# Attention kernel: row maxima sent into the row by DMA, the fold in mid-unit, additions and maxima alternating on VectorE

## The diff under test

The maxima no longer pass TensorE and ScalarE: four DMAs a query group move the columns of `nm` (128 values each) straight into the row, and `row_in` counts 64 a group instead of 16. VectorE waits for the older row before it writes `nm`. In a unit TensorE runs the two maximum products right behind the scores, ahead of the products with v; in a unit with a fold, the fold follows the products with v, then come projections and transpositions of v, and the maximum products are last. VectorE sums the probabilities one unit later than before, and alternates: addition, maximum, addition, maximum; the division behind the fold comes after the first addition of the fold's own unit.

```diff
--- before.py
+++ after.py
@@ -44,7 +44,7 @@
 BANK_MX = [4, 5]
 BANK_PV = 6
 BANK_ACC = 7
-BANK_FOLD, BANK_TURN_MAX = BANK_MX
+BANK_FOLD = BANK_MX[0]
 
 
 
@@ -178,8 +178,7 @@
         rs = sb("rs", [P, 2, W])
         o_st = sb("o_st", [P, 2, 4, DH])
         nm4 = sb("nm4", [P, 2, 4, NT])
-        nm = sb("nm", [P, 2, 4])
-        nm_t = sb("nm_t", [4, 2, P], F32R)
+        nm = sb("nm", [P, 2, 4], F32R)
         rden = sb("rden", [P, 4])
         carrier = sb("carrier", [P, 1])
         ident = sb("ident", [P, P])
@@ -231,7 +230,7 @@
         v_full, vt_ready, turn_full, v_hi, v_lo = sem("v_full"), sem("vt_ready"), sem("turn_full"), sem("v_hi"), sem("v_lo")
 
         mx_full, mx_free = sem("mx_full"), [sem("mx_free0"), sem("mx_free1")]
-        nm_ready, nm_full, nm_t_ready = sem("nm_ready"), sem("nm_full"), sem("nm_t_ready")
+        nm_ready = sem("nm_ready")
         row_in = [sem(f"row_in{q}") for q in range(NT)]
 
         s_ready, e_ready, ph_ready, pl_ready = sem("s_ready"), sem("e_ready"), sem("ph_ready"), sem("pl_ready")
@@ -285,9 +284,11 @@
 
             def max_row(h, s, q):
 
-                sp.wait_ge(nm_t_ready, h * NT + q + 1)
-                sp.dma_start(q_lm[s][DH:DH + 1, q * W:(q + 1) * W].bitcast(F32).rearrange("o (a b) -> o a b", a=4),
-                             nm_t[:, q % 2, :].bitcast(F32)).then_inc(row_in[q], 16)
+                sp.wait_ge(nm_ready, h * NT + q + 1)
+                with nc.allow_non_contiguous_dma(reason="columns of maxima into a row"):
+                    for i in range(4):
+                        k = q * W + i * P
+                        sp.dma_start(q_lm[s][DH:DH + 1, k:k + P].bitcast(F32), nm[:, q % 2, i:i + 1].bitcast(F32)).then_inc(row_in[q], 16)
 
             def store_heads(b, b_h, h, q):
                 sp.wait_ge(o_ready, h * NT + q + 1)
@@ -490,12 +491,6 @@
                 src = ps[:, bank, :].rearrange("p (t c) -> p t c", c=P)[:, :, s * DH:(s + 1) * DH]
                 nc.scalar.activation(v_hl[:, s, t * 4:(t + 1) * 4, 0:DH], src, ACT.Copy).then_inc(v_hi, 1)
 
-            def max_columns(h, q, bank=BANK_TURN_MAX):
-                act.wait_ge(nm_full, h * NT + (q + 1))
-
-                act.wait_ge(row_in[(q + 2) % NT], h * 16 if q < 2 else h * 16 + 16)
-                nc.scalar.activation(nm_t[:, q % 2, :], ps[0:4, bank, 0:P], ACT.Copy).then_inc(nm_t_ready, 1)
-
             def take_output(slot, q):
 
                 act.wait_ge(pv_done, slot.units + (q + 1) * UPB)
@@ -515,10 +510,6 @@
                     v_rows(slot.pair + 1, t)
                 if u - 1 in V_TURN[slot.odd] and slot.has_next:
                     v_halves(slot.h + 1, 1 - s, V_TURN[slot.odd][u - 1], slot.units)
-                if u - 1 in NM_TURN:
-                    ahead, q = divmod(NM_TURN[u - 1], NT)
-                    if not ahead or slot.has_next:
-                        max_columns(slot.h + ahead, q)
                 if u == SPLIT_QK and slot.has_pair:
                     split_qk(slot.h + 2)
                 if u == SPLIT_V and slot.has_pair and not slot.odd:
@@ -615,7 +606,6 @@
                 for t in range(NT):
                     v_halves(b * HEADS, 0, t, b * (HEADS * UNITS), bank=t)
                 act.wait_ge(rows_set, (b + 1) * 4)
-                max_columns(b * HEADS, 0, bank=BANK_ACC)
                 split_qk(b * HEADS + 1)
                 for slot, u in opening(b):
                     unit(slot, u)
@@ -681,6 +671,7 @@
                 if step == 4 * NT - 1:
                     for parity in range(2):
                         dve.wait_ge(mx_free[parity], half + (n + 2 - parity) // 2)
+                    dve.wait_ge(row_in[(q + 2) % NT], h * 64 if q < 2 else h * 64 + 64)
                     nc.vector.tensor_reduce(nm[:, q % 2, :], nm4[:, q % 2, :, :], op=ALU.min, axis=AX.X).then_inc(nm_ready, 1)
 
             def sum_block(slot, u, i):
@@ -806,12 +797,6 @@
             def unit(slot, u):
                 s = slot.odd
 
-                if u - 1 in FOLD and not (slot.first and u - 1 == LAG):
-                    q = FOLD[u - 1]
-                    if q < 0:
-                        take_fold(slot.h - 1, NT - 1, slot.stores - 16 * NT // 2)
-                    else:
-                        take_fold(slot.h, q, slot.stores, direct=not slot.has_next)
                 t = ended(QK_PROJ, u)
                 if t is not None and slot.has_next:
                     qk_remainders(slot.h + 1, 1 - s, t)
@@ -822,10 +807,19 @@
                 if u == SPLIT_V and slot.has_pair and not slot.odd:
                     split_v(slot.pair + 1)
 
+                steps = max_steps(slot, u)
                 for i in range(2):
-                    sum_block(slot, u, i)
-                for i, (ahead, q, step) in enumerate(max_steps(slot, u)):
-                    reduce_max(slot.h + ahead, q, step, slot.mx, slot.mx_half, 2 * u + i)
+                    if u or not slot.first:
+                        sum_block(slot, u - 1, i)
+                    if i == 0 and u in FOLD and not (slot.first and u == LAG):
+                        q = FOLD[u]
+                        if q < 0:
+                            take_fold(slot.h - 1, NT - 1, slot.stores - 16 * NT // 2)
+                        else:
+                            take_fold(slot.h, q, slot.stores, direct=not slot.has_next)
+                    if steps:
+                        ahead, q, step = steps[i]
+                        reduce_max(slot.h + ahead, q, step, slot.mx, slot.mx_half, 2 * u + i)
 
             dve.wait_ge(par_in, 80)
             dve.wait_ge(const_ready, 1)
@@ -916,6 +910,8 @@
                     if not slot.has_next:
                         beside_last(b, u)
 
+                for i in range(2):
+                    sum_block(Slot(b + 1, 0, 0), -1, i)
                 output_norm(b, 2)
                 take_fold(b * HEADS + (HEADS - 1), NT - 1, 0, direct=True, bank=BANK_ACC)
                 for half in range(2):
@@ -999,10 +995,6 @@
                 nc.tensor.matmul(ps[:, BANK_MX[n % 2], :], q_hh[s][:, qs:qs + P], k_hl[s][:, kc * W:(kc + 1) * W],
                                  start=True, stop=True).then_inc(mx_full, 1)
 
-            def turn_max(h, q, bank=BANK_TURN_MAX):
-                pe.wait_ge(nm_ready, h * NT + (q + 1))
-                nc.tensor.matmul(ps[0:4, bank, 0:P], nm[:, q % 2, :], ident[:, :], start=True, stop=True).then_inc(nm_full, 1)
-
             def fold_output(slot, q, bank=BANK_FOLD):
 
 
@@ -1038,7 +1030,7 @@
                 q, j = divmod(u, UPB)
                 s = slot.odd
                 if j == 0:
-                    pe.wait_ge(row_in[q], slot.h * 16 + 16)
+                    pe.wait_ge(row_in[q], slot.h * 64 + 64)
                 w = slice(q * W, (q + 1) * W)
                 for i in range(2):
                     n = 2 * u + i
@@ -1054,14 +1046,13 @@
             def unit(slot, u):
                 s = slot.odd
                 scores(slot, u)
+                if not folds(slot, u):
+                    maxima(slot, u)
                 if u >= LAG or not slot.first:
                     probs_times_v(slot, u - LAG)
-                for i, (ahead, q, step) in enumerate(max_steps(slot, u)):
-                    if i == 0 and folds(slot, u - 1):
-                        pe.wait_ge(o_ready, slot.h * NT + (FOLD[u - 1] + 1))
-                    if i == 1 and turns_max(slot, u - 1):
-                        pe.wait_ge(nm_t_ready, slot.h * NT + (NM_TURN[u - 1] + 1))
-                    scores_for_max(slot.h + ahead, s ^ ahead, q, step, slot.mx_half, 2 * u + i)
+                if folds(slot, u):
+                    pe.wait_ge(mx_free[0], slot.mx_half + steps_before(slot, u))
+                    fold_output(slot, FOLD[u])
                 if u in QK_PROJ and slot.has_next:
                     t, part, parts = QK_PROJ[u]
                     if u == 0:
@@ -1091,25 +1082,22 @@
                     else:
                         pe.wait_ge(vt_ready, slot.pair * NT + 2 * NT)
                     turn_v(slot.h + 1, slot.pair + slot.odd, t)
-                if turns_max(slot, u):
-                    ahead, q = divmod(NM_TURN[u], NT)
-                    pe.wait_ge(mx_free[1], slot.mx_half + steps_done(slot, u))
-                    turn_max(slot.h + ahead, q)
                 if folds(slot, u):
-                    pe.wait_ge(mx_free[0], slot.mx_half + steps_done(slot, u))
-                    fold_output(slot, FOLD[u])
+                    maxima(slot, u)
+
+            def maxima(slot, u):
+                for i, (ahead, q, step) in enumerate(max_steps(slot, u)):
+                    if i == 0 and folds(slot, u):
+                        pe.wait_ge(o_ready, slot.h * NT + (FOLD[u] + 1))
+                    scores_for_max(slot.h + ahead, slot.odd ^ ahead, q, step, slot.mx_half, 2 * u + i)
 
             def folds(slot, u):
 
                 return u in FOLD and not (slot.first and u == LAG)
 
-            def turns_max(slot, u):
-
```

(10 more changed lines are left out.)

## The computation

```python
xp = jnp.transpose(_gn(x), (0, 2, 3, 1))              # group norm, channels last
xn = _layernorm(xp, gamma1, beta1)
q, k, v = jnp.split(xn @ w_qkv + b_qkv, 3, axis=-1)   # then split into 8 heads
scores = jnp.einsum('bhqd,bhkd->bhqk', q, k) * 64 ** -0.5
attn = jax.nn.softmax(scores, axis=-1)
o = jnp.einsum('bhqk,bhkd->bhqd', attn, v)            # heads joined again
o = _layernorm(o, gamma2, beta2) @ w_out + b_out + xn
return x + jnp.transpose(o, (0, 3, 1, 2))
```

## Where the time went without the edit

| | before |
|---|---|
| time, median of three (lowest, highest) | 4443.39 us (4437.94, 4444.24) |
| profiled execution: time, span | 4433.3 us, 4431.6 us |
| TensorE (PE) busy, matmuls | 3857.3 us, 87%, 16,688 |
| VectorE (DVE) busy | 3476.2 us, 78% |
| ScalarE (ACT) busy | 2733.5 us, 62% |
| GpSimd (POOL) busy | 2635.2 us, 59% |
| mean granted clock of TensorE | 0.95 |

### Profiler output for the unedited kernel

How to read it: one execution, slowest core, us unless ns; L and a number is a source line. 1 busy time by engine, 2 the same in 40 slices (tenths; PEclk the granted TensorE clock), 3 DMA queues, 4 the chain that set the end, 5 groups by cost and what they waited for, 6 DMA issues and landing times.

```text
span 4431.6 us, 65667 instructions
## 1 busy us (share of the span) xinstructions
PE 3857.3 (87%) x16688; PEld 2948.2 (67%) x16688; DVE 3476.2 (78%) x5614; ACT 2733.5 (62%) x4101; POOL 2635.2 (59%) x1100
## 2 busy tenths in 40 slices
PE   5898988988789898998878989899887998989888
PEld 3676766766566676776656767676665776767666
DVE  6877877887777777778787777778878877777785
ACT  2666666666366666666636666667654666666664
POOL 4566666664456666666446666666635665666662
PEclk8999999998899999999889999999998999999998
DMA  2000000011300000001220000000122000000012
GB/s 93 18 18 20 16 16 18 18 50 65 105 19 17 21 18 19 18 13 50 79 91 19 18 19 18 20 17 15 56 88 74 20 14 21 18 19 18 15 55 67
DMA packets 173092, 151.86 MB, mean 34 GB/s; under 512 B 110736, under 2 KB 127632, under 8 KB 170640
## 3 DMA queue, kind: packets, MB, share of 16 engines
q1 hardware_dynamic: 172688, 147.15, 11.7%
HBM read 65.05 MB, written 48.23 MB: 26 GB/s over the span
## 4 chain that ended last, share of the span: by engine, by line
PE 48%; DVE 24%; issue 17%; ACT 6%; POOL 2%; DVEq 1%; DMA 1%; ACTq 0%; POOLq 0%; SPq 0%
PE ps L979 10%; DVE nm L679 10%; DVE ps L696 6%; PE ps L1051 6%; PE ps L999 5%; PE ps L1032 5%; PE ps L1052 5%; PE ps L1033 5%; ACT probs L531 4%; PE ps L1015 4%; PE ps L1016 2%; POOL pl L410 1%; PE ps L1004 1%; DVE ps L700 1%; PE ps L1159 1%
## 5 line engine op out<-in xcount | busy, mean ns | idle before, releaser
L410 POOL TENSOR_TENSOR pl<-probs,ph 128x1024 fp32r<-128x1024 f32 x1024 | 2438.1, 2391 | 1445.1 <-ACT ph L535 1438.7
L531 ACT ACTIVATE probs<-ps 128x512 f32<-128x512 f32 x2048 | 1112.6, 593 | 585.2 <-PE ps L1052 568.9
L679 DVE TENSOR_REDUCE nm<-ps 128x1 f32<-128x512 f32 x2048 | 1311.8, 682 | 49.8 <-PE ps L999 46.3
L535 ACT ACTIVATE ph<-probs 128x1024 fp32r<-128x1024 f32 x1024 | 1085.9, 1060 | 309.0 <-PE ps L1033 294.8
L696 DVE TENSOR_TENSOR ps<-ps,probs 128x512 f32<-128x512 f32 x896 | 624.6, 697 | 413.7 <-ACT probs L531 375.2
L1032 PE MATMUL ps<-ph,v_hl 128*128 128x512 f32 x2048 | 848.2, 414 | 45.1 <-ACT ot L503 29.7
L1051 PE MATMUL ps<-q_hh,k_hl 128*128 128x512 f32 x2048 | 863.1, 421 | 25.7 <-issue 21.1
L1033 PE MATMUL ps<-pl,v_hl 128*128 128x512 f32 x2048 | 832.1, 406 | 0.0
L1052 PE MATMUL ps<-q_lm,k_h 128*128 128x512 f32 x2048 | 828.0, 404 | 0.0
L999 PE MATMUL ps<-k_hl,q_hh 128*128 128x512 f32 x2048 | 722.5, 421 | 114.6 <-DVE nm L679 97.9
L700 DVE TENSOR_TENSOR ps<-ps,probs 128x512 f32<-128x512 f32 x896 | 626.9, 700 | 43.2 <-ACT probs L531 8.8
(11 more groups left out here) (106 smaller groups left out, 3336.2 us busy)
## 6 DMA issues: line engine op xcount, KB each, us to landing
xb<-in_x_dram SPq DMA_DIRECT2D x16, 1024.0 KB, 8.2
z_scratch<-xb SPq DMA_DIRECT2D x16, 1024.0 KB, 4.6
q_hh<-q_hh SPq DMA_DIRECT2D x128, 128.0 KB, 2.2
k_h<-k_hl SPq DMA_DIRECT2D x128, 128.0 KB, 2.3
vt<-z_scratch SPq DMA_DIRECT2D x64, 256.0 KB, 3.0
out_dram<-vt SPq DMA_DIRECT2D x64, 256.0 KB, 3.1
o_scratch<-o_st SPq DMA_DIRECT2D x112, 128.0 KB, 2.0
ob<-o_scratch SPq DMA_DIRECT2D x16, 896.0 KB, 8.1
```

The costliest lines, as they stand in the source:

```text
L410: nc.gpsimd.tensor_tensor(pl[:, u % 2, :], probs[:, u % 2, :], ph[:, u % 2, :], ALU.subtract).then_inc(pl_ready, 1)
L531: e = nc.scalar.activation(probs[:, u % 2, i * W:(i + 1) * W], ps[:, BANK_S[(2 * u + i + 64 * s) % 3], :], ACT.Exp, scale=SCALE).then_inc( ...
L535: nc.scalar.activation(ph[:, u % 2, :], probs[:, u % 2, :], ACT.Copy).then_inc(ph_ready, 1)
L679: nc.vector.tensor_reduce(nm4[:, q % 2, i, kc:kc + 1], ps[:, BANK_MX[n % 2], :], op=ALU.max, axis=AX.X, negate=True).then_inc(mx_free[n % ...
```

## Expected

No engine was taken as full; waits between engines cost the time, and GpSimd's 2.43 us a unit bounds the light units. 4443 - 364 (gains) + 130 (return) = 4209, rounded to 4200 us, range 4090 to 4310.

## Measured

Change in run time: +1.1%.

The changed kernel takes 4488.28 us (median of four runs, 4486.77 to 4494.04); the kernel before, run beside it, 4442.66 us. The ratio is 1.0107, 95% interval 1.0089 to 1.0124: slower by 1.1%, where 4200 us was forecast.

The account below looks back on a forecast made before the run.

Parts of the forecast that it names:

- The transposition of the maxima: On TensorE: removing the transpositions of the maxima takes about 214 us of idle and 50 us of work away, 264 us.
- The four transfers of a row: DMA into the row: they have about four units, over 10 us, before their row is read; nothing counted.
- Fold in mid-unit: TensorE's idle before the fold: the fold waits for an older maximum, freeing perhaps 40 of 42.5 us.
- alternation on VectorE: Alternating additions and maxima gives about 0.12 us a unit in the half of 1,024 units without projection: 60 us.
- 100 us back behind the folds: Behind a fold, maxima of two units follow closely and the second waits: 0.8 us at each of 124 folds.
- VectorE's backlog: Backlog cleared while TensorE waited at the transposition is met at the next maximum product, ahead of products with v: 30 us.
- The way to the slower side: Late products with v delay ph and GpSimd's subtraction, 0.6 us in half the units, 1 us at folds: about 4480 us; slower 0.06.

## Review

### Why the forecast of 4200 us was wrong

The main cause: the two maximum products stand ahead of the products with v. TensorE takes its matmuls in program order, so where it has to wait for VectorE's reductions, the products with v wait too, though their inputs are complete. With nothing but this order put back the changed kernel takes 4200.67 us instead of 4488.28 us. It costs 287.6 us, about 187 us as added idle before the maximum products (402.4 against 215.9 us) and about 104 us as a lower TensorE clock (mean 0.947 of a span of 4485.5 us, against 0.968 of 4200.4 us). The Trainium skill, page "TensorE: Matmul & The Clock Gate", section "Step-by-step: what each phase is for", says that matmuls stay in program order. The trace agrees: products with v whose last input was complete at 400.17 us started at 403.55 us, behind two maximum products with waits of 1.41 and 0.69 us.

Step by step:

- **The transposition of the maxima, its idle and its work, lies on TensorE's path, 264 us.** Right that it is on the path. With only the row by DMA in place of transposition and copy, and all orders as before, the kernel took 4165.88 us against 4433.22 us: 267 us. That the figure fits so closely is in part luck: 42 us of the idle came back before the maximum products (114.6 to 156.9 us), and TensorE's busy time fell by 98.7 us, 48 us more than the 50.2 us of the transpositions, at a mean granted clock of 0.964 instead of 0.950. The prediction had no term for the clock.
- **The four transfers of a row cost nothing.** Right: they land in a median of 2.0 us, TensorE waits for none of them in the changed kernel, and the kernel with them alone shows the whole gain.
- **Fold in mid-unit and alternation on VectorE: gains of 40 and 60 us, and 100 us back behind the folds.** The sum of nothing is about right (4157.96 us with the row by DMA and these two, against 4165.88 us with the row by DMA alone); the three single terms were not measured, so the sum can be right by luck. The idle before the fold did fall from 42.5 us to 0.0, and between these two kernels VectorE's busy time fell by 80 us (3471.8 to 3391.6 us) for 8 us of time. The 60 us were counted on half of the 1,024 units; by the kernel's plan 592 carry no projection, which would make them 71 us.
- **VectorE's backlog, met at the next maximum product ahead of the products with v: 30 us.** This is the step that failed, and by more than a factor of nine: 287.6 us. The prediction named the place but priced only the wait. For the wait by itself 30 us was fair: with the row by DMA alone, where the products with v stand first, the idle before the maximum products grew by 42 us. It did not price what the wait holds up: 0.9 us of products with v that used to run inside it, and, behind longer waits, matmuls that start 0.43 us apart instead of 0.23 us, at a granted clock of 0.50. In one and the same unit behind a projection this makes 4.69 us from one exponential to the next, against 2.40 us.
- **The additions put off by one unit** had no term. Compared with the additions in their own unit they cost 43 us with the products with v first (4200.67 against 4157.96 us), and save 65 us with the maxima first (4488.28 against 4553.18 us).
- **The way to the slower side** was that the products with v start late enough to push `ph` and GpSimd's subtraction back, with nothing of the gain from the transposition kept, about 4480 us, and it was given little chance. Its first half happened: the products with v start late, and so does `ph` (its idle for them rose from 294.8 to 616.1 us, and falls to 105.3 us with nothing but the order put back). That the time is lost through the late subtraction is not what the traces show: TensorE waited 13.0 us for it before the change, 15.5 us in the change and 32.6 us with the order put back, where the kernel is 287.6 us faster (the rows below). The time went on TensorE itself, as waits before the maximum products and at a lower clock. Nor was the gain from the transposition lost; the order outweighed it. And 4480 us is not the sum of the terms given: 0.6 us in 512 units and 1 us at 124 folds are 431 us, and 4443 - 364 + 431 = 4510 us, and more if nothing of the removed wait is kept. That 4480 lies near 4488 us is luck.

```profile
PE ps L1032 <- POOL pl L410: 13.0, 13, 2.2
...
PE ps L1024 <- POOL pl L411: 15.5, 16, 2.2
...
PE ps L1024 <- POOL pl L411: 32.6, 56, 2.2
```

(TensorE's first product with v waiting for the subtraction, us in total, times, longest us: the kernel before, the change, the change with the order put back.)

By parts, in the order in which the kernels were compared: 4433 - 267 (row by DMA) - 8 (fold, alternation) + 43 (additions put off) + 288 (order) = 4489 us. Each part is a difference between two neighbouring kernels, so the sum closes by itself, and the size of a part depends on the others: with the additions in their own unit the order costs 395 us (4553.18 against 4157.96 us). That the change with nothing but the order put back takes 4200.67 us, the figure that was forecast, is a coincidence of these parts.

What tempts to a wrong reading is the page after the change: the exponentials' wait of 425.5 us for VectorE's second addition is new and large. Taken away, it left the kernel slower (4553.18 us); and with the products with v first it is larger (567.3 us) in a faster kernel. A large wait of an engine that has time to spare (ScalarE is busy 60% of the span) need not be a cause.

What stays open: VectorE's lateness has several sources, and only one was tested by itself. Halving its reductions (each reads 256 of 512 columns) made the kernel 189 us faster and left the cost of the order at 256 us, so the load of the reductions is not what makes the order dear; the rest of VectorE's load was not varied. In the unit shown it is late because its remainders, which stand first, wait 1.67 us for ScalarE's copies; how much of the whole this makes was not measured.

### What to carry to other kernels

On an engine that runs in order, put work whose inputs are ready ahead of work that has to wait for another engine: before moving an instruction forward, list what then stands behind its wait, and price that work and the clock behind the standstill, not the wait alone. Decide it at the units where the wait is longest; the full units say next to nothing (0.03 to 0.15 us here, against 1.7 to 2.5 us). Make such parts one at a time: here the row by DMA alone was worth 6%, and the order of the matmuls ate all of it.

### What was not expected of the hardware

Waits of this length stood before a fall of the clock: behind 1.41 and 0.69 us of idle before two neighbouring matmuls, the granted clock was 0.97 up to 1.3 us behind the start of the second and then 0.50 for 3.0 us, and behind 0.40 and 0.70 us it stayed at 1.00. Over the span the mean granted clock moved with the order of the matmuls alone, 0.947 with the maxima ahead against 0.968 with the products with v first. And 512 transfers of one column of 128 values of four bytes into a row, which look costly (they raise the DMA packets of the program from 173,092 to 245,789), landed in a median of 2.0 us and cost no time that shows in the changed kernel; the longest total that any of the traces puts down to them is 4.1 us of idle before TensorE's scores, with the reductions halved.
